# Graph network kernel: ranks before keys, a node table projected and stored by groups, and batch-norm sums added up over tiles before one matmul

## The chip, the core and the metric

One NeuronCore of a Trainium2 chip runs the whole program. The metric is device time in microseconds of one execution; lower is better. The engines named below are TensorE (PE, with its weight loads as PEld), VectorE (DVE), ScalarE (ACT), GpSimd (POOL) and SyncE (SP), which only issues transfers.

## What is computed

Four graph layers follow one another on 3125 nodes with 64 features and 103125 edges whose destinations are sorted; each layer reads `relu(layernorm(x))` and adds its result to `x`. The first three are sums over incoming edges followed by small projections. The last one, with the batch norm behind it, is what the change touches most:

```python
x_i = node_attrs[source]; x_j = node_attrs[target]
z = concatenate([x_i, x_j, edge_attrs], axis=-1)
h = sigmoid(z @ W_f + b_f) * softplus(z @ W_s + b_s)
message = segment_sum(h, source, num_segments=3125)
mean = mean(message, axis=0)
var = mean((message - mean) ** 2, axis=0)
normed = (message - mean) * rsqrt(var + 1e-5) * gamma + beta
return node_attrs + normed
```

## The kernel before

Nodes lie in 25 tiles of 128 (`TILES`), taken four at a time in 7 groups (`GROUPS`, the last group has one tile). Every engine has its own instruction list, written out by hand; the order on an engine is the order of the program, and engines meet only at semaphores. There are six stages.

The head prepares indices. VectorE compares the source tile of every edge with each of 25 tiles (`oh_tile`, line 436) while ScalarE counts them (line 843). VectorE then finds which blocks of edges meet which window of destinations (lines 443 to 459, and TensorE transposes those at line 990), makes the keys (lines 464 to 469) and two low-bit columns (470 to 473), reduces the transposed hits and makes the ranges of the windows (478 to 499), and then, from the counts that TensorE added up (lines 1000 and 1001, semaphore `s_pre`), the rank of each edge in a table ordered by source tile: a first part of 130 columns (`rank_part`, lines 518 to 525, `s_place`), a second part of 676 later. Once the first part is there, GpSimd begins to move edge rows to their rank with 806 indirect transfers (`move`, line 362), with a few other gathers in between. Behind the ranks VectorE goes on to a loop that counts destinations (line 534).

The second stage builds a dense adjacency in `adj` window by window (TensorE line 1026, VectorE line 582). The third runs five passes (`LAYERS`) of matmuls with it (lines 1060 and 1065), the layernorms done by VectorE in `finish_group`, with the square root on ScalarE (`root`, line 905).

The fourth stage projects the nodes for the last layer. After the last layernorm VectorE raises `s_cat`; TensorE transposes a group of nodes (line 1157), ScalarE keeps it (line 934), TensorE multiplies each tile with 256 columns of weights, the bias in row 65 (line 1170), and VectorE copies each tile out (`pq`, line 732). The right half goes to DRAM as `table_q` by five SP transfers (line 313). The left half is split into three bf16 parts `p3` over all 25 tiles at once, by turns between ScalarE (line 939) and VectorE (lines 745 and 751). VectorE also makes `reached`, TensorE sums it (line 1175), and `tile_of` and `tile_at` come out of that (lines 747 and 748).

The fifth stage is the edge loop: 214 turns of four chunks of 128 edges. SP loads four chunks (line 320), GpSimd gathers their `table_q` rows with four indirect transfers (line 393), VectorE compares sources (line 760), TensorE forms the sums (1204, 1207), VectorE adds the gathered rows (772) and forms the messages (783 to 802) with ScalarE, and TensorE scatters them into PSUM (1218). `load` waits for `s_tr` and `s_add`, and a gather waits for the load and for the add two turns earlier.

The tail adds `hs` to `xs` (line 818), copies the messages out of PSUM (822), sums over nodes with 25 matmuls with a matrix of ones (line 1246), subtracts the mean (825), squares (826), sums again with 25 matmuls (1251), and scales, shifts and adds on VectorE (832 to 834) before two SP transfers store the result (330, 331).

Of the kernel before, what the change touches and what calls it, by code (L numbers as in the profile page):

```python
# [6 lines left out]
FEAT = 64  # L7
N_EDGES = 103125
P = 128
TILES = -(-N_NODES // P)  # L10
# [11 lines left out]
PIECES = ((0, 16), (16, TILES))  # L22
ECAT = EDGE_D + 2
# [23 lines left out]
ARENA = 18600  # L47
# [6 lines left out]
def gnn_program(nc, x, src_cols, dst_cols, dst_rows, src_lines, edges, e16, sage_wl, sage_bl, sage_wr, sage_we,  # L54
# [7 lines left out]
    with ExitStack() as ctx:  # L62
# [12 lines left out]
        def views(base, wanted, limit):  # L75
            found, at = {}, 0
            for name, words, dt in wanted:
# [33 lines left out]
                        ("tile_f", COLS, f32), ("rank", COLS, f32), ("at", COLS, f32), ("counts", TILES, f32),  # L111
# [21 lines left out]
                  for b in range(2))  # L133
# [8 lines left out]
                        ("msg", TILES * FEAT, f32), ("pq", TILES * 256, f32), ("zeros", 256, bf16),  # L142
# [3 lines left out]
        pq = M["pq"].rearrange("p (t w) -> p t w", t=TILES)  # L146
# [15 lines left out]
        wpq = sb("wpq", [FEAT + 1, 4 * FEAT], f32)  # L162
        ecat = sb("ecat", [P, TILES, ECAT], f32)
        vecs = sb("vecs", [P, 3, FEAT], f32)
# [44 lines left out]
        s_pq = sem("s_pq"); s_pf = sem("s_pf"); s_pa = sem("s_pa"); s_io3 = sem("s_io3"); s_p3 = sem("s_p3")  # L209
# [10 lines left out]
        s_tile = sem("s_tile"); s_msg = sem("s_msg"); s_sum = sem("s_sum"); s_sq = sem("s_sq"); s_sqs = sem("s_sqs")  # L220
# [43 lines left out]
        def _(sp):  # L264
# [20 lines left out]
            for k, (w, b_row) in enumerate(((wf, bf_), (ws, bs_))):  # L285
                moves += [(wpq[0:64, 64 * k:64 * (k + 1)], w[0:64, :]),
                          (wpq[0:64, 128 + 64 * k:128 + 64 * (k + 1)], w[64:128, :]),
                          (wpq[64:65, 128 + 64 * k:128 + 64 * (k + 1)], b_row)]
            for k, v in enumerate((gcn_b, gamma, beta)):
                moves.append((vecs[:, k, :], v.rearrange("o f -> (o f)").partition_broadcast(P)))  # L290
# [10 lines left out]
            for b in range(2):  # L301
                sp.wait_ge(s_moved[b], 16 * BATCH * (BATCHES // 2))

# [22 lines left out]
            for k in range(FOURS % 4):  # L326
                load(FOURS // 4, k)
            sp.wait_ge(s_fin, 1)
            full = (TILES - 1) * P
            sp.dma_start(out[0:full, :].rearrange("(t p) f -> p t f", p=P), xs[:, 0:TILES - 1, :]).then_inc(s_out, 16)  # L330
            sp.dma_start(out[full:N_NODES, :], xs[0:LAST, TILES - 1, :]).then_inc(s_out, 16)
            sp.wait_ge(s_out, 32)

        @block.gpsimd
        def _(pool):
# [49 lines left out]
            pool.wait_ge(s_pq, 16 * (TILES // 5))  # L385
# [910 lines left out]
```

## Time and profile before

| | us |
|---|---|
| median of 3 runs (lowest to highest) | 2444.13 (2442.55 to 2450.78) |
| the profiled execution's own time | 2440.36 |
| its span, first to last instruction | 2438.6 |

| engine | busy us | share of the span |
|---|---|---|
| TensorE | 1820.5 | 75% |
| TensorE weight loads | 1238.5 | 51% |
| VectorE | 1695.7 | 70% |
| ScalarE | 1188.3 | 49% |
| GpSimd | 1762.6 | 72% |

The profile's shares are averages over six stages that have different limits. Times of rows are counted from the span's start; what lies around the span is 1.8 us.

### The profile page before, as it was taken

To read this page: it belongs to the slowest core of one execution; us is meant where nothing else is said; L and a number is where in the kernel's file an instruction comes from. 1 tells how busy PE (TensorE), PEld (TensorE's weight loads), DVE (VectorE), ACT (ScalarE), POOL (GpSimd) and SP (SyncE) were. 2 spreads that over 40 slices of the span, in tenths; PEclk is the share of its full clock that TensorE was granted. 3 is DMA by queue.
4 is the path that set the end of the run, shared out by engine and by line. 5 is a ranking of instruction groups with operands and counts; after the bars stand their busy time and mean duration, and the time that the engine had idled before them with its cause. 6 is when DMAs were issued, how large, how long until landed. Compare 5 with 4: busy or idle time off the path is not lost.

```text
span 2438.6 us, 50345 instructions
## 1 busy us (share of the span) xinstructions
PE 1820.5 (75%) x12761; PEld 1238.5 (51%) x12841; DVE 1695.7 (70%) x4038; ACT 1188.3 (49%) x2039; POOL 1762.6 (72%) x1731
## 2 busy tenths in 40 slices
PE   1630888888886989999867777777777778777775
PEld 0620444444443555555545556565555556555554
DVE  9999877778776355112367777777777777777764
ACT  3103887878884101000145555555555555555551
POOL 1687777777777777777757777777777777777770
PEclk8555999999998999999857777677777776777765
DMA  8011111111111111111122222222222222222252
GB/s 277 26 38 48 23 24 26 28 26 25 29 25 41 28 28 29 29 27 30 26 64 63 61 62 64 61 63 61 64 62 63 62 62 64 63 61 63 62 55 21
DMA packets 148582, 123.95 MB, mean 51 GB/s; under 512 B 95379, under 2 KB 133507, under 8 KB 148488
## 3 DMA queue, kind: packets, MB, share of 16 engines
q0 software_dynamic: 55184, 73.72, 12.5%
q1 hardware_dynamic: 90088, 48.41, 7.7%
q10 hardware_dynamic: 3216, 0.82, 0.1%
q14 instruction: 66, 0.54, 0.1%
q8 instruction: 28, 0.46, 0.1%
HBM read 91.45 MB, written 31.37 MB: 50 GB/s over the span
## 4 chain that ended last, share of the span: by engine, by line
PE 35%; issue 22%; DVE 18%; POOL 16%; DVEq 6%; DMA 2%; ACT 1%; POOLq 0%; ACTq 0%
POOL adj L393 16%; PE ps L1026 7%; PE ps L1060 6%; PE ps L1065 6%; PE ps L1204 5%; PE ps L1207 3%; DVEq L228 3%; DVE arena L582 3%; DMA adj<-table_q,adj 2%; DVE adj L522 2%; DVE adj L524 1%; PE ps L1106 1%; DVE adj L772 1%; PE ps L1105 1%; PE ps L1189 1%
## 5 line engine op out<-in xcount | busy, mean ns | idle before, releaser
L393 POOL DMA_INDIRECT adj<-table_q,adj x856 | 869.3, 1016 | 299.9 <-issue 266.3
L362 POOL DMA_INDIRECT table_e<-payload,edge_at x806 | 833.2, 1034 | 305.9 <-issue 245.4
L1026 PE MATMUL ps<-arena 128*128 128x288 bf16 (+1 forms) x1911 | 432.1, 353 | 179.3 <-DVE arena L582 153.9
L1204 PE MATMUL ps<-adj 68*128 68x256 f32 x856 | 397.7, 557 | 202.5 <-issue 116.4
L1026 PEld LDWEIGHTS ps<-arena 128*128 128x128 bf16 x1960 | 210.6, 141 | 370.7 <-DVE arena L582 222.7
L1207 PEld LDWEIGHTS ps<-adj 128*128 128x128 bf16 x2568 | 252.7, 127 | 110.3 <-issue 61.7
L772 DVE TENSOR_TENSOR adj<-ps,adj 128x512 f32<-128x512 f32 x214 | 147.9, 691 | 225.8 <-PE ps L1207 140.9
L1207 PE MATMUL ps<-adj 128*128 x2568 | 298.2, 273 | 0.0
L1204 PEld LDWEIGHTS ps<-adj 68*128 68x128 f32 x856 | 173.6, 252 | 231.8 <-issue 212.8
L582 DVE TENSOR_SCALAR arena<-arena 128x800 bf16<-128x800 int16 x588 | 242.4, 442 | 67.4 <-PE ps L1026 42.5
L947 ACT CAST adj<-ps 128x512 bf16<-128x512 f32 x214 | 124.0, 580 | 201.2 <-PE ps L1192 200.9
L965 ACT ACTIVATE adj<-adj 128x256 f32<-128x256 f32 x214 | 89.1, 416 | 256.5 <-DVE adj L785 256.5
L877 ACT ACTIVATE arena<-arena 128x800 bf16<-128x800 int16 x196 | 188.8, 963 | 31.8 <-PE ps L1026 14.9
L1218 PE MATMUL ps<-adj 128*128 128x64 bf16 x2568 | 147.9, 220 | 73.4 <-issue 66.0
L760 DVE SCALAR_TENSOR_TENSOR adj<-adj 128x256 bf16<-128x256 f32 x428 | 188.0, 481 | 10.7 <-issue 10.2
L1218 PEld LDWEIGHTS ps<-adj 128*128 128x128 bf16 x2568 | 134.9, 118 | 114.0 <-issue 104.0
L1060 PE MATMUL ps<-adj,arena 128*128 128x512 bf16 (+1 forms) x846 | 169.9, 356 | 21.6 <-DVE arena L656 19.9
L1065 PE MATMUL ps<-adj,arena 128*65 128x512 bf16 (+1 forms) x875 | 174.8, 353 | 5.9 <-DVE arena L659 5.8
L880 ACT ACTIVATE arena<-arena 128x800 bf16<-128x800 bf16 x196 | 170.7, 871 | 6.2
L676 DVE TENSOR_TENSOR arena<-ps,scale 128x256 f32<-128x256 f32 (+1 forms) x35 | 13.9, 396 | 214.3 <-PE ps L1106 213.9
L955 ACT ACTIVATE adj<-adj 128x512 f32<-128x512 f32 x214 | 135.7, 634 | 30.6 <-DVE adj L772 29.7
L913 ACT COPY arena<-ps 128x512 f32<-128x512 f32 (+1 forms) x35 | 18.6, 531 | 257.2 <-PE ps L1065 257.2
(225 smaller groups left out, 2816.1 us busy)
## 6 DMA issues: line engine op xcount, KB each, us to landing
table_e<-arena SPq DMA_DIRECT2D x1, 14552.0 KB, 48.6
adj<-table_e SPq DMA_DIRECT2D x214, 68.0 KB
payload<-in_edges SPq DMA_DIRECT2D x62, 221.0 KB, 2.5
adj<-table_q,adj POOLq DMA_INDIRECT x856
table_e<-payload,edge_at POOLq DMA_INDIRECT x806
table_q<-adj SPq DMA_DIRECT2D x5, 320.0 KB, 2.3
arena<-in_x ACTq DMA_DIRECT2D x1, 800.0 KB, 5.6
out_x<-arena SPq DMA_DIRECT2D x1, 768.0 KB
```

Source lines behind the costliest of these rows:

```text
L362: g.indirect_dma_start(out=table_e, out_offset=bass.IndirectOffsetOnAxis(ap=at, axis=0), in_=payload[:, b, c, :], in_offset=None).then_inc ...
L393: g.indirect_dma_start(out=pair_of("gq", k % 2, 512)[:, P * c:P * (c + 1)], out_offset=None, in_=table_q, in_offset=bass.IndirectOffsetOnA ...
L582: dve.tensor_scalar(oh_mv[:, k % RING, :], B["iota"], B["key_mv"][:, chunk_of(first, c)], None, ALU.is_equal).then_inc(s_oh, 1)
L760: last = dve.scalar_tensor_tensor(M["oh"][:, 512 * (k % 4) + 256 * h:512 * (k % 4) + 256 * (h + 1)].rearrange("p (c n) -> p c n", c=2), M[ ...
L772: dve.tensor_tensor(pair_of("z", b, 512), bank(4 + 3 * b), pair_of("gq", b, 512), ALU.add).then_inc(s_add, 1)
L877: a.activation(far[:, q, :], B["iota"], ACT.Abs, scale=-1.0, bias=B["key_mv"][:, chunk_of(first, c)]).then_inc(s_far, 1)
L1026: last = mm(adj_acc[b][:, lo:lo + n], low, oh_mv[:, slot, lo:lo + n], start=start, stop=False)
L1060: mm(bank((GROUPS * l + g) % 2, cols(g)), y12[:, l % 2, k, :], A3[:, k, 512 * g:512 * g + cols(g)], start=(k == 0), stop=(k == TILES - 1))
L1065: last = mm(bank(2 + (GROUPS * l + g) % 2)[0:65, 0:cols(g)], y3[:, l % 2, k, 0:65], A3[:, k, 512 * g:512 * g + cols(g)], start=(k == 0), s ...
L1204: mm(bank(4 + 3 * b)[:, P * c:P * (c + 2)], pair_of("et", b, 2 * P)[0:2 * PAYLOAD, P * (c // 2):P * (c // 2 + 1)], w_edge, start=True, sto ...
L1207: last = mm(o, pair_of("oht", b, 512)[:, P * c:P * (c + 1)], M["p3"][:, ds(tiles[c // 2] * (3 * P) + P * part, P)], start=False, stop=(c % ...
L1218: last = mm(ps[:, ds(tiles[c // 2] * FEAT, FEAT)], M["oh"][:, 512 * slot + P * c:512 * slot + P * (c + 1)], pair_of(part, b, 256)[:, FEAT ...
```

## The change

First, in the head, VectorE makes the two low-bit columns, waits for the counts, and makes the first part of the ranks; keys and window ranges come behind that. TensorE sums the counts before it transposes the window ranges, into bank 6 instead of bank 3. Second, the node projection is split: the part for `table_q` (`q`) is made first, a group at a time, kept by ScalarE and stored by seven transfers; a group is transposed as soon as its layernorm is done (`s_hs`). The other part (`p`) follows by groups into banks 4 and 5; VectorE adds its bias (now in `vecs`) as it copies it out, and splits it by groups in turns with ScalarE. SP's wait for the moves stands behind these stores. The square root of the last group stands behind four copies on ScalarE. Third, in the tail VectorE adds up the messages over tiles inside a partition, straight from PSUM, and one matmul sums over partitions; the squares likewise, with a second small matmul for the partly filled last tile. `xs + hs` and the `beta` are added by GpSimd behind its last gather, and the last scaling and the store go in two parts (14 and 11 tiles).

```diff
+HALVES = ((0, 14), (14, TILES))
@@ sync: stores of the table, result @@
-            for b in range(2):
-                sp.wait_ge(s_moved[b], 16 * BATCH * (BATCHES // 2))
             sp.wait_ge(s_wb0, 1)
...
-            for t in range(0, TILES, 5):
-                sp.wait_ge(s_catU, GROUPS + t + 5)
-                sp.dma_start(rows_q[:, t:t + 5, :], pq[:, t:t + 5, P:2 * P]).then_inc(s_pq, 16)
+            for g in range(GROUPS):
+                sp.wait_ge(s_catU, GROUPS + g + 1)
+                sp.dma_start(rows_q[:, tiles_of(g), :], M["q"][:, P * 4 * g:P * tiles_of(g).stop].rearrange(
+                    "p (t w) -> p t w", w=P)).then_inc(s_pq, 16)
+            for b in range(2):
+                sp.wait_ge(s_moved[b], 16 * BATCH * (BATCHES // 2))
...
             sp.wait_ge(s_fin, 1)
+            sp.dma_start(out[0:cut * P, :].rearrange("(t p) f -> p t f", p=P), xs[:, 0:cut, :]).then_inc(s_out, 16)
+            sp.wait_ge(s_fin, 2)
+            sp.dma_start(out[cut * P:full, :].rearrange("(t p) f -> p t f", p=P), xs[:, cut:TILES - 1, :]).then_inc(s_out, 16)
@@ gpsimd, behind the last gather @@
+            g.tensor_tensor(xs, xs, hs, ALU.add).then_inc(s_rest, 1)
+            pool.wait_ge(s_rest, 1)
+            g.tensor_tensor(xs, xs, vecs[:, 2:3, :].broadcast_to([P, TILES, FEAT]), ALU.add).then_inc(s_rest, 1)
@@ vector: head @@
             v.wait_ge(s_in, 32)
+            ... (kb, dlo, kb, dhi: lines 470 to 473 of before)
+            v.wait_ge(s_pre, 1)
+            ... (lines 502 to 514 and rank_part of before)
+            rank_part(slice(0, FIRST), S["base"], 1.0)
             dve.tensor_scalar(ka, dst_i, 5, 7, ALU.logical_shift_right, ALU.logical_shift_left)
...
             v.wait_ge(s_hitT, 1)
@@ vector: projection @@
+            for step in range(GROUPS + 2):
+                if step < GROUPS:
+                    tt = tiles_of(step)
+                    n = tt.stop - tt.start
+                    v.wait_ge(s_po, step + 1)
+                    dve.tensor_tensor(pf[:, tt, :], bank(4 + step % 2, P * n).rearrange("p (t w) -> p t w", w=P),
+                                      vecs[:, 3:5, :]...broadcast_to([P, n, P]), ALU.add).then_inc(s_pb, 1)
+                if 1 <= step <= GROUPS:
+                    tt = tiles_of(step - 1)
+                    v.wait_ge(s_pa, step)
+                    dve.tensor_tensor(pf[:, tt, :], pf[:, tt, :], p3[:, tt, 0, :], ALU.subtract).then_inc(s_pf, 1)
+                if step >= 2:
+                    tt = tiles_of(step - 2)
+                    v.wait_ge(s_pm, step - 1)
+                    dve.tensor_tensor(p3[:, tt, 2, :], pf[:, tt, :], p3[:, tt, 1, :], ALU.subtract).then_inc(s_p3, 1)
+            v.wait_ge(s_io3, 1)
             dve.tensor_scalar(M["reached"][t, :], M["span_no"][t, :], M["begins"][t, :], None, ALU.is_ge).then_inc(s_reach, 1)
...
+            v.wait_ge(s_p3, GROUPS)
+            link(dve.memset(M["zeros"], 0.0))
+            v.sem_inc(s_p3, 1)
@@ vector: tail @@
-            link(dve.tensor_tensor(xs, xs, hs, ALU.add))
             v.wait_ge(s_tile, 1)
-            dve.tensor_copy(M["msg"], ps[:, 0:TILES * FEAT]).then_inc(s_msg, 1)
+            dve.tensor_reduce(bn[:, 2, :], ps[:, 0:TILES * FEAT].rearrange("p (t f) -> p f t", f=FEAT), AX.X, ALU.add).then_inc(s_msg, 1)
             v.wait_ge(s_sum, 1)
...
-            link(dve.tensor_tensor(msg, msg, bn[:, 0:1, :].broadcast_to(wide), ALU.add))
+            link(dve.tensor_tensor(msg, sums, bn[:, 0:1, :].broadcast_to(wide), ALU.add))
-            dve.tensor_tensor(ts, msg, msg, ALU.mult).then_inc(s_sq, 1)
+            link(dve.tensor_tensor(ts, msg, msg, ALU.mult))
+            dve.tensor_reduce(bn[:, 2, :], ts[:, 0:TILES - 1, :].rearrange("p t f -> p f t"), AX.X, ALU.add).then_inc(s_sq, 1)
...
+            v.wait_ge(s_rest, 2)
+            for lo, hi in HALVES:
+                link(dve.tensor_tensor(msg[:, lo:hi, :], msg[:, lo:hi, :], bn[:, 2:3, :].broadcast_to(part), ALU.mult))
+                dve.tensor_tensor(xs[:, lo:hi, :], xs[:, lo:hi, :], msg[:, lo:hi, :], ALU.add).then_inc(s_fin, 1)
@@ scalar @@
+            keep_turned(0)
+            keep_turned(1)
             for g in range(GROUPS):
+                keep_q(g)
+                if g + 2 < GROUPS:
+                    keep_turned(g + 2)
+                if g == 1:
+                    root(tiles_of(GROUPS - 1), 1)
...
+            for step in range(GROUPS + 1):
+                if step < GROUPS:
+                    act.wait_ge(s_pb, step + 1)
+                    a.copy(p3[:, tt, 0, :], pf[:, tt, :]).then_inc(s_pa, 1)
+                if step:
+                    act.wait_ge(s_pf, step)
+                    a.copy(p3[:, tt, 1, :], pf[:, tt, :]).then_inc(s_pm, 1)
@@ tensor @@
+            pe.wait_ge(s_counts, 1)
+            mm(bank(6)[:, 0:TILES], ones[:, :], S["counts"], start=True, stop=True)
+            mm(bank(6)[:, 64:64 + TILES], E["before"], S["counts"], start=True, stop=True).then_inc(s_pre, 1)
             pe.wait_ge(s_ext, 1)
...
+            turn_nodes(0)
+            turn_nodes(1)
             for g in range(GROUPS):
                 pe.wait_ge(s_catS, GROUPS + g + 1)
+                if g >= 4:
+                    pe.wait_ge(s_catU, GROUPS + g - 3)
+                node_rows(g, bank(g % 4), 1).then_inc(s_catO, 1)
+                if g + 2 < GROUPS:
+                    turn_nodes(g + 2)
+            for g in range(GROUPS):
+                if g >= 2:
+                    pe.wait_ge(s_pb, g - 1)
+                node_rows(g, bank(4 + g % 2), 0).then_inc(s_po, 1)
+            pe.wait_ge(s_catU, 2 * GROUPS)
             pe.sem_inc(s_tr, 4)
...
-            for t in range(TILES):
-                last = mm(bank(6, FEAT), ones[:, :], msg[:, t, :], start=(t == 0), stop=(t == TILES - 1))
-            last.then_inc(s_sum, 1)
+            mm(bank(6, FEAT), ones[:, :], bn[:, 2, :], start=True, stop=True).then_inc(s_sum, 1)
...
+            mm(bank(7, FEAT), ones[:, :], bn[:, 2, :], start=True, stop=False)
+            mm(bank(7, FEAT), ones[0:LAST, :], ts[0:LAST, TILES - 1, :], start=False, stop=True).then_inc(s_sqs, 1)
```

In `node_rows` each tile of a group takes one matmul of 128 weight columns, 64 rows deep.

## Rows read from the trace of the kernel before

**Rows 1.** Windows by stage: stretch, length, busy time by engine, clock, DMA share, GB/s.

```profile
0.00:242.00 242.00, 66.48 (x850) 61.90 (x853) 228.35 (x336) 61.28 (x157) 145.50 (x133) 0.58 0.32 98
1245.00:2395.00 1150.00, 859.67 (x7266) 670.34 (x7264) 865.56 (x2134) 651.75 (x1285) 860.13 (x852) 0.72 0.26 61
2395.00:2439.00 44.00, 22.95 (x116) 22.38 (x116) 15.35 (x15) 1.08 (x2) 0.00 (x0) 0.50 0.08 19
```

**Rows 2.** Groups by line of the edge loop: busy, mean ns, idle before it.

```profile
L393 POOL DMA_INDIRECT adj<-table_q,adj x852 | 860.4, 1010 | 279.6 <-issue 265.4 <-DVE adj L772 14.2
```

**Rows 3.** Timeline of the head: start, duration, engine, line, operation, idle before.

```profile
31.53 0.19 ACT L843 ACTIVATION_READ_ACCUMULATOR adj<-adj 128x1 f32 x1
31.53 4.97 PE L990 MATMUL ps<-ident,adj 101*98 101x101 f32 x32 [31.53 <-DVE adj L459]
35.67 0.58 DVE L470 TENSOR_SCALAR adj<-adj 128x808 int32<-128x808 int32 x1
38.13 1.91 DVE L478 TENSOR_REDUCE ext<-ps 98x2 f32<-98x808 f32 x2
41.02 0.62 PE L1000 MATMUL ps<-adj,ones 128*128 128x25 f32 x2
44.38 0.18 DVE L503 TENSOR_SCALAR adj<-ps 128x25 f32<-128x25 f32 x1
69.00 2.13 POOL L362 DMA_INDIRECT table_e<-payload,edge_at  x1 [60.53 <-DVE edge_at L525]
```

**Rows 4.** Chain that ended last, node projection: start, length, what; one group.

```profile
1205.18 3.41 PE ps L1170 x8
1208.59 0.85 PE ps L1157 x4
```

**Rows 5.** Timeline around the node projection, all engines.

```profile
1197.56 0.21 ACT L905 ACTIVATE stat<-stat 128x4 f32<-128x4 f32 x1 [3.66 <-DVE stat L643]
1205.22 0.58 ACT L934 COPY arena<-ps 64x512 f32<-64x512 f32 x1 [1.15 <-PE ps L1157]
1214.43 0.25 POOL L383 IOTA adj<- 128x128 int32 x1
1231.38 0.43 DVE L742 TENSOR_SCALAR adj<-adj 25x428 f32<-25x428 int32 x1
1231.43 26.10 SPq L320 DMA_DIRECT2D adj<-table_e  x6
1231.86 1.79 PE L1175 MATMUL ps<-adj,ones 25*128 25x428 f32 x2 [1.72 <-DVE adj L742]
1234.57 3.49 POOL L393 DMA_INDIRECT adj<-table_q,adj  x1 [19.45 <-DMA adj<-table_e]
1240.14 3.49 DVE L751 TENSOR_TENSOR adj<-adj 128x3200 bf16<-128x3200 f32 x1 [1.65 <-ACT adj L939]
1240.88 3.57 POOL L393 DMA_INDIRECT adj<-table_q,adj  x1 [0.30 <-issue]
```

**Rows 6.** Windows of TensorE alone: stretch, length, busy, granted clock, DMA share, GB/s.

```profile
1220.00:1230.00 10.00, 10.00 (x27) 0.50 0.26 79
```

**Rows 7.** Timeline of the end of the edge loop and of the tail.

```profile
2383.43 0.94 POOL L393 DMA_INDIRECT adj<-table_q,adj  x1 [0.30 <-issue]
2390.61 0.69 DVE L772 TENSOR_TENSOR adj<-ps,adj 128x512 f32<-128x512 f32 x1 [2.62 <-DMA adj<-table_q,adj]
2396.55 1.82 DVE L818 TENSOR_TENSOR arena<-arena 128x1600 f32<-128x1600 f32 x1
2400.28 10.93 PE L1246 MATMUL ps<-adj,ones 128*128 128x64 f32 x50 [2.60 <-DVE adj L822]
2415.24 11.12 PE L1251 MATMUL ps<-arena,ones 128*128 128x64 f32 x50 [4.04 <-DVE arena L826]
2433.36 0.38 SPq L330 DMA_DIRECT2D out_x<-arena  x1
```

**Rows 8.** Timeline of the head again: an instruction of GpSimd that is no transfer.

```profile
5.66 2.03 POOL L348 IOTA arena<- 128x1024 int16 x1
```

More of the change, by code:

```diff
@@ L284, in _ @@
                       (wcat[81:82, :], sage_bl)]
[L285 to L289, printed above, removed]
+            for k, w in enumerate((wf, ws)):
+                moves += [(wpq[:, 64 * k:64 * (k + 1)], w[0:64, :]),
+                          (wpq[:, 128 + 64 * k:128 + 64 * (k + 1)], w[64:128, :])]
+            for k, v in enumerate((gcn_b, gamma, beta, bf_, bs_)):
                 moves.append((vecs[:, k, :], v.rearrange("o f -> (o f)").partition_broadcast(P)))
@@ L415, in _ @@
             dve.memset(w12[:], 0.0)
-            dve.memset(wpq[64:65, :], 0.0)
             link(dve.memset(w3[:], 0.0))
@@ L463, in _, with rank_part @@
             src_i, dst_i, ka, kb = S["src_i"], S["dst_i"], S["ka"], S["kb"]
+            link(dve.tensor_scalar(kb, dst_i, P - 1, None, ALU.bitwise_and))
+            link(dve.tensor_copy(S["dlo"], kb))
+            link(dve.tensor_scalar(kb, dst_i, 7, None, ALU.logical_shift_right))
+            link(dve.tensor_copy(S["dhi"], kb))
+            v.wait_ge(s_pre, 1)
+            total, earlier = bank(6)[:, 0:TILES], bank(6)[:, 64:64 + TILES]
+            link(dve.tensor_scalar(S["spans"], total, float(SPAN - 1), None, ALU.add))
+            link(dve.tensor_copy(S["spans_i"], S["spans"]))
+            link(dve.tensor_scalar(S["spans_i"], S["spans_i"], SPAN.bit_length() - 1, None, ALU.logical_shift_right))
+            link(dve.tensor_copy(S["spans"], S["spans_i"]))
+            link(dve.tensor_scalar(S["spans"], S["spans"], 1.0, None, ALU.max))
+            link(dve.tensor_tensor_scan(S["upto"], S["spans"], ones[:, 0:TILES], 0.0, ALU.add, ALU.mult))
+            link(dve.tensor_tensor(span0[:], S["upto"], S["spans"], ALU.subtract))
+            link(dve.tensor_scalar(S["base"], span0[:], float(SPAN), -1.0, ALU.mult, ALU.add))
+            link(dve.tensor_tensor(S["base"], S["base"], earlier, ALU.add))
+            link(dve.tensor_tensor(S["last"], S["base"], S["counts"], ALU.add))
+            link(dve.tensor_scalar(S["last"], S["last"], -1.0, -1.0, ALU.mult, ALU.add))
+            rank, at = S["rank"], S["at"]
+            def rank_part(part, init, sign):
+                n = part.stop - part.start
+                every = ones[:, 0:1].broadcast_to([P, n])
+                for t in range(TILES):
+                    link(dve.tensor_tensor_scan(rank[:, part], oh_tile[:, t, part], every, init[:, t:t + 1],
+                                                ALU.add, ALU.mult))
+                    link(dve.copy_predicated(at[:, part], oh_tile[:, t, part].bitcast(i16), rank[:, part]))
+                dve.tensor_scalar(edge_at[:, part], at[:, part], sign, None, ALU.mult).then_inc(s_place, 1)
+            rank_part(slice(0, FIRST), S["base"], 1.0)
             dve.tensor_scalar(ka, dst_i, 5, 7, ALU.logical_shift_right, ALU.logical_shift_left)
@@ L997, in _ @@
             last.then_inc(s_extT, 1)
-            pe.wait_ge(s_counts, 1)
-            mm(bank(3)[:, 0:TILES], ones[:, :], S["counts"], start=True, stop=True)
-            mm(bank(3)[:, 64:64 + TILES], E["before"], S["counts"], start=True, stop=True).then_inc(s_pre, 1)
             dlo2, dhi2 = (S[k].rearrange("p (b n c) -> p b n c", b=2, c=BLOCK) for k in ("oh_dlo", "oh_dhi"))
```

124 lines of the change are left out of this document (42 added, 82 removed).

## The prediction

> **What bounds the kernel now.** I read the windows by stage first, then the chain that ended last, then the timelines of the three places that the change touches. The head and the tail are chains of single engines: VectorE is busy 228.35 of the head's 242 us, and in the tail's 44 us no engine is busy for long beside another; the clock there is 0.50, the lower level of 1.2 GHz [rows 1]. The edge loop takes 1150 us, and GpSimd sets its pace: its gathers are 860.4 us of work and wait 265.4 us for nothing but their own issue, together 1125.8 us or 98% of the stage, and only 14.2 us for VectorE [rows 2]. So the loop keeps its length whatever happens ahead of it, and a loop that starts earlier ends earlier by as much. What counts is: does the chain of VectorE get longer in the head, when can the loop begin, and how long is the tail.
>
> **The head.** Before, VectorE is never idle while TensorE transposes the hits: that takes 4.97 us from 31.53, to 36.50, and VectorE meanwhile makes keys and low-bit columns, until 38.13 [rows 3]. Now only the low-bit columns stand there, 38.13 - 35.67 = 2.46 us, so VectorE is through at 31.5 + 2.46 = 33.96 and waits for the counts. ScalarE's last count is in at 31.53 + 0.19 = 31.72, but TensorE takes the sums behind the transposes: two pairs of matmuls, of which one pair is 0.62 us, overlapped about 1.0 in all [rows 3]. They are ready at about 37.5. VectorE idles 3.5 us. The keys (35.67 - 31.5 = 4.2 us) and the window ranges (44.38 - 38.13 = 6.25 us, one short wait for TensorE included) are not removed but stand behind the ranks, so the rest of the VectorE chain is unchanged in length: the head ends **3.5 us later** (0.6 of it unsure, by the overlap of the sums). What it buys is an earlier first move: 69.00 before [rows 3], less 4.2 + 6.25 and plus 3.5, so from about 62.2, or a little later if the edge rows are not loaded. That is 5 to 7 us for GpSimd's moves, which end at 1214.43 [rows 5] and would end at about 1208. I price this at nothing: in the changed program the loads of the loop wait for `s_tr`, raised behind the `p` products at 1227 (below), so the moves end with 18 us in hand. If that cover went, the gain would be the whole 5 to 7 us.
>
> **The node projection**, in times of the trace of before; the 3.5 us are added at the end. Before, one group costs 3.41 us of products and 0.85 us of transposes [rows 4], 7 groups in series with VectorE's copies; then come the bf16 parts over all tiles, by turns, which end with line 751 at 1240.14 + 3.49 = 1243.63 [rows 5]. Now ScalarE is free behind the square root of the sixth group at 1197.56 + 0.21 = 1197.77, and one copy of 0.58 [rows 5] lets TensorE start the products at 1198.4; the transposes of two groups were made before. A tile takes half the columns, 3.41 / 8 = 0.43 us, and the transposes of a group 0.85 [rows 4]. TensorE is the slower side: 25 x 0.43 + 17 x 0.85 / 4 = 14.3 us, so `q` is done at 1212.7. ScalarE's two copies per group (1.2 us) fit under a group's 2.56. The square root of the last group stands behind four copies, at about 1204.5; its group is transposed only at about 1210, so this delay is covered. Seven stores, of which six lie under the products, replace five; the queue of SP holds nothing else there, as its wait for the moves stands behind them.
>
> The `p` products of the first group are done 1.75 us later, at 1214.6. From there VectorE sets the pace: three operations of 128x512 a step, 0.69 each [rows 7], and 0.04 between them, so 2.2 us. Two steps of one and two operations, four of three, and three with the small last group come to 14.8 us: parts done at 1229.4. Behind them, in series now, stand `reached` (0.43), TensorE's sum (1.79, from 1231.86) [rows 5], three operations for `tile_of`, `tile_at` and the lane (about 1.4, by line 742's 0.43 on as many columns), and a small memset with its handoffs (0.5): 4.1 us. Sources can be compared from 1233.5, where before it was from 1243.63: **10.1 us earlier**, or 6.6 with the 3.5 us of the head.
>
> Can GpSimd follow? TensorE's last `p` group waits for VectorE's add of the fifth, at 1223.0, so `s_tr` comes at 1223.6 + 3.5 = 1227.1. Before, load to first gather is 1234.57 - 1231.43 = 3.14 us [rows 5], so gathers begin at 1230.3, against 1234.57. Eight gathers at about 1.3 us [rows 2] end at 1241, and the third turn waits for the first add anyway, which moves with the comparison of sources. In bounds: nothing is gained below 0 (if every step of the parts pays 1.5 us more of handoffs between engines, 7 x 1.5 = 10.5 us, which no row shows), and 17 us are gained at the full clock (a rival, below).
>
> **The clock.** TensorE stood at granted 0.50, the level of 1.2 GHz, through 10.00 us in which it was busy for 10.00 with the old products [rows 6]; I take that level for all products here. The Trainium skill, "TensorE: Matmul & The Clock Gate", section "What's actually happening", says that activity releases the throttle; the row speaks against it for these products. By the page the stage would be 7 us shorter still.
>
> **The tail.** From the end of the last message at 2396.55 [rows 7] the program before needs 2433.36 - 2396.55 = 36.8 us to the first store. After, in us from there: the scatter and closing matmuls (1.1, now seen because line 818 no longer covers them); a sum over tiles of 1600 elements from PSUM (1.85, like line 478, 1.91 for two of 808 [rows 3]); one matmul instead of 25, 2 of 50 instructions: 10.93 / 50 = 0.22 each [rows 7], with a fixed 0.2 it is 0.65; the scaled mean (0.26); subtract and square, 1.86 each like line 818 [rows 7]; the sum of squares (1.8); two matmuls (1.05); variance, root, reciprocal and gamma (1.4, kept); scaling and adding in two parts, 1.1 + 1.1 + 0.9 + 0.9. Sum 15.9, so **20.9 us less**. The last store has 10 tiles instead of 24. Before, 2438.6 - 2433.36 = 5.2 us follow the issue; if that went with the size, 3 us are saved, if it is fixed, none; I take 1.5. No row has a sum that jumps between tiles; if it ran at half pace both cost 3.6 us more together, and I take the rows' pace, since reads of PSUM and of SBUF cost alike in them.
>
> GpSimd's two additions are new. No row shows one. From below stands line 818, 1.82 us for the same on VectorE [rows 7]; the slowest plain GpSimd instruction took 2.03 for 1024 elements [rows 8], which gives 3.2 for 1600 and 6.3 if two inputs count twice. I take 3.2, the nearest to a GpSimd row. They start behind the last gather, 2383.43 + 0.94, and are waited for only 13 us into the tail, at 2409: hidden, even at 6.3 each. But they meet VectorE's last messages. That the two engines shut each other out is seen: the gather at 1240.88 took 3.57 instead of 0.94, until line 751 (two operands in SBUF) had ended at 1243.63 [rows 5, 7]. If it holds the other way, the first addition keeps VectorE off from 2384.7 to 2387.9 and the second from 2388.4 to 2391.6; behind that 2.2 us of messages and gates are due before line 772, which slips from 2390.61 [rows 7] to 2393.8: **3.2 us** lost. At 1.82 nothing is lost (VectorE idles 2.62 there), at 6.3 it is 9.3. The Trainium skill, "SBUF — State Buffer", section "Who interferes with whom", says that VectorE with two SBUF inputs and a GpSimd instruction that reads SBUF block each other for a whole instruction, whoever came first; the trace shows one direction. Its "GPSIMD Engine Reference", section on elementwise cycle accounting, has 4497 ns for an addition of 2048, so 3.5 us here as an estimate; the sum would lose 3.8 by it, and without the rule nothing.
>
> **Sum.** +3.5 (head) - 10.1 (projection) - 20.9 - 1.5 (tail) + 3.2 (additions) = -25.8 us. The profiled execution took 2440.36 us, so 2414.6; the median shown is 2444.13, 3.8 above it, and the forecast for a median is 2444.1 - 25.8 = **2418.3 us**.
>
> **The rivals.** *Full clock in the projection* (chance 0.15). For it: TensorE comes from the layers' long products and now has work almost at once. Against: a gap of some 2 us until the first copy, and rows 6. A group would take 1.4 us, ScalarE's copies then being the slower side: 5.5 us off `q`, 0.9 off the first `p` group, 0.9 off line 1175: 7.3, so 2411.0. This is what the page on the gate gives.
> *The head costs nothing* (0.06), if the sums overtake the transposes: 2414.8. Nothing in the program order allows it.
> *The projection doesn't start the loop sooner* (0.10): handoffs of 1.5 us a step; 2428.4. For it: each step crosses to ScalarE and back twice. Against: line 1175 began 0.05 us behind line 742 [rows 5].
> *Additions at 6.3 us and jumping sums at half pace* (0.10): 6.1 + 3.6 more, 2428.0.
> *The loop falls into a slower phase* (0.04): GpSimd's gathers are stretched when they meet VectorE's operations, mean 1010 ns against 940 for a free one [rows 2, 7]. A start with other offsets could settle with more meetings. It eats all the gain from 25.8 / 852 = 30 ns more per gather, and at a mean of 1060 the kernel takes 2418.3 + 42.6 = 2460.9, slower than before. Against: the same waits tie the engines in every turn, so the phase should not remember its start.
>
> **How the numbers follow.** The forecast has 0.55 with a range of its own of 2411 to 2426 (0.6 of the head, 7 of the projection's handoffs, 3.6 of sums, 1.5 of the store, most of 0 to 6 for the additions). With full clock and the cheap head below, and half of the two dear cases above, 2408 to 2430 leaves out under 0.2. About 0.3%, 7.3 us, is what a measurement of this kernel can tell from no change. Slower by more needs the phase (0.04); within it needs both dear cases together (0.03); faster has 0.93.
>
> **What would show it.** VectorE idle for 3 to 4 us ahead of the first rank; the first move at 62 to 64; the moves' end near 1208 and no load waiting for it; products of 128 columns at 0.43 us and granted 0.50; line 751's counterpart done near 1233 and the first gather near 1230; the loop as long as before, with a mean gather of 1010 ns; GpSimd's additions at about 3 us each and a late last add of rows; a tail of 16 to 17 us from the last message to the last store. I am wrong if the loop's length changes by more than 5 us or if the additions stretch the last turns by more than 9.

## The result, and the profile after

The changed kernel takes 2421.7 us (median of 5 runs, 2420.3 to 2428.2) where the kernel before takes 2442.55 in the same comparison: a ratio of 0.9918, with a 95% interval of 0.9900 to 0.9936, or 20.85 us less. The forecast was 2418.3, with 25.8 us less. The profiled execution took 2423.04 us, with a span of 2420.3. The total is near the forecast, but its terms are not: one of them, the price of the additions on GpSimd, was nearly four times too small, the tail brought less than forecast, and a gain that was never priced made up for most of both.

Windows by stage of the changed kernel (columns as in [rows 1]; the stages begin and end a little elsewhere):

```profile
0.00:242.00 242.00, 65.25 (x848) 60.73 (x849) 221.37 (x332) 59.86 (x156) 148.59 (x128) 0.57 0.33 98
1236.00:2382.00 1146.00, 853.83 (x7217) 662.63 (x7216) 857.28 (x2123) 648.49 (x1274) 868.71 (x855) 0.72 0.26 62
2382.00:2421.00 39.00, 9.06 (x76) 6.79 (x74) 27.44 (x33) 7.30 (x13) 9.02 (x4) 0.50 0.25 28
```

In the same 242 us of the head VectorE is busy 7 us less (221.37 against 228.35): two waits that the trace of before does not have, 3.71 and 3.36 us in the rows below, come to as much. In the loop GpSimd is busy for nearly all but the gaps between its own instructions, as before. The tail has shrunk, and GpSimd, which did nothing there, now works in it: 7.2 of its 9.02 us are the two additions, the rest the last two gathers.

The head of the changed kernel, from its timeline (start, duration, engine, line, operation, idle before):

```profile
9.85 6.79 DVE L441 TENSOR_SCALAR adj<-adj 128x806 bf16<-128x806 int16 x24
31.57 0.40 PE L1029 MATMUL ps<-adj,ones 128*128 128x25 f32 x2 [0.43 <-ACT adj L857]
32.30 0.18 DVE L476 TENSOR_SCALAR adj<-ps 128x25 f32<-128x25 f32 x1 [3.71 <-PE ps L1030]
67.69 2.01 POOL L365 DMA_INDIRECT table_e<-payload,edge_at  x1 [59.22 <-DMA payload<-in_edges]
161.10 2.30 POOL L365 DMA_INDIRECT table_e<-payload,edge_at  x1 [0.30 <-issue]
228.46 3.49 DVE L562 TENSOR_TENSOR adj<-adj 128x6400 int16<-128x6400 int16 x1 [3.36 <-ACT adj L883]
```

The first row is one that the forecast passed over. `tile_f`, the tile number of every edge's source, is a 16-bit integer after the change (neither the text nor the excerpt of the diff ahead of the prediction says so), and a compare takes 6.79 / 24 = 0.28 us. Before, with 32-bit numbers, it took 12.29 / 25 = 0.49:

```profile
9.56 12.29 DVE L436 TENSOR_SCALAR adj<-adj 128x806 bf16<-128x806 f32 x25
```

So VectorE is 5 us ahead when it goes idle for the 3.71 us that were forecast, and the idle ends with ScalarE's counts, not with the transposes. The first move comes at 67.69 and not at 62 to 64: it waits for its edge rows. Single moves then take 2.30 us in the second part of the ranks, and VectorE waits 3.36 us at line 562 for rows that GpSimd gathered late; no such wait is in the trace of before.

Around the node projection (same columns; [rows 5] are the rows of before):

```profile
1202.98 2.08 PE L1199 MATMUL ps<-wpq,adj 64*128 64x128 f32 x8 [3.05 <-ACT adj L941]
1204.98 1.06 PE L1194 MATMUL ps<-ident,arena 128*64 128x128 f32 x4
1217.31 13.16 PE L1199 MATMUL ps<-wpq,adj 64*128 64x128 f32 x60
1229.18 0.68 DVE L749 TENSOR_TENSOR adj<-adj 128x512 f32<-128x512 f32 x1
1230.98 0.68 DVE L749 TENSOR_TENSOR adj<-adj 128x512 f32<-128x512 f32 x1
1231.33 0.25 POOL L386 IOTA adj<- 128x128 int32 x1
1232.99 12.54 SPq L320 DMA_DIRECT2D adj<-table_e  x5
1234.59 0.42 DVE L755 TENSOR_SCALAR adj<-adj 25x428 f32<-25x428 int32 x1
1235.86 0.97 POOL L396 DMA_INDIRECT adj<-table_q,adj  x1 [3.83 <-DMA adj<-table_e]
1238.83 1.69 DVE L771 SCALAR_TENSOR_TENSOR adj<-adj 128x256 bf16<-128x256 f32 x4 [0.29 <-PEq L1225]
```

Sources are compared from 1238.83 (1243.90 before), so the projection has become shorter. But the moves end at 1231.33 (line 386 stands behind them) instead of 1214.43, and only then, at 1232.99, does SP issue the first load of the loop. The `p` products had let it go at 1230.47. The first gather is at 1235.86, later than the 1234.57 of [rows 5].

The granted clock there, from the windows of TensorE alone (columns as in [rows 6]), and the group of the loop's gathers (columns as in [rows 2]):

```profile
1220.00:1230.00 10.00, 10.00 (x49) 0.50 0.17 46
```

```profile
L396 POOL DMA_INDIRECT adj<-table_q,adj x855 | 869.7, 1017 | 281.1 <-issue 267.5 <-DVE adj L783 9.8 <-DMA adj<-table_e 3.8
```

Products are at the granted 0.50, that is 1.2 GHz, as taken. A gather takes 1017 ns in the mean, 7 more than in [rows 2]. From the first gather to the last it is 1147.3 us (1148.9 before). But the first and the fourth gather of before took 3.49 and 3.57 us [rows 5]; from the fifth on it is 1142.3 us against 1138.7, so the loop itself is 3.6 us longer.

The tail (columns as in [rows 7]):

```profile
2383.17 0.95 POOL L396 DMA_INDIRECT adj<-table_q,adj  x1 [0.30 <-issue]
2384.15 3.58 POOL L405 TENSOR_TENSOR arena<-arena 128x1600 f32<-128x1600 f32 x1
2384.76 3.27 DVE L804 TENSOR_TENSOR adj<-adj 128x256 f32<-128x256 f32 x1
2387.81 3.62 POOL L407 TENSOR_TENSOR arena<-arena,vecs 128x1600 f32<-128x1600 f32 x1
2388.12 3.46 DVE L807 CAST adj<-adj 128x256 bf16<-128x256 f32 x1
2393.42 0.68 DVE L783 TENSOR_TENSOR adj<-ps,adj 128x512 f32<-128x512 f32 x1
2399.00 0.43 DVE L813 TENSOR_TENSOR adj<-adj 128x256 bf16<-128x256 f32 x1
2400.52 1.82 DVE L832 TENSOR_REDUCE bn<-ps 128x64 f32<-128x1600 f32 x1 [1.09 <-PE ps L1285]
2407.10 2.72 DVE L838 TENSOR_REDUCE bn<-arena 128x64 f32<-128x1536 f32 x1
2416.77 0.38 SPq L333 DMA_DIRECT2D out_x<-arena  x1
```

The last gather stands where it stood (2383.17 against 2383.43 in [rows 7]); from it to the end it is 2420.3 - 2383.17 = 37.1 us instead of 2438.6 - 2383.43 = 55.2. So in this pair of traces the whole gain shows in the tail, and what the head and the projection gained is gone by the last gather. That is what had to be explained.

### The profile page after: what moved, and what is told of

Its sections match the earlier page's. It is cut to its first block, busy times and chain, and to the rows that moved or that the text cites. A ratio compares the mean times of both kernels' runs of the same rounds, so it can differ in the third digit from the quotient of the medians.

```text
span 2420.3 us, 50282 instructions
## 1 busy us (share of the span) xinstructions
PE 1801.7 (74%) x12717; PEld 1218.1 (50%) x12797; DVE 1685.5 (70%) x4031; ACT 1197.0 (49%) x2058; POOL 1789.4 (74%) x1733
## 4 chain that ended last, share of the span: by engine, by line
PE 29%; POOL 25%; issue 23%; DVE 10%; DVEq 5%; DMA 3%; SPq 2%; ACT 1%; POOLq 0%; ACTq 0%
POOL adj L396 20%; PE ps L1060 8%; PE ps L1094 6%; PE ps L1099 6%; POOL table_e L365 4%; DVEq L228 3%; DVE arena L587 3%; PE ps L1249 2%; SPq L291 2%; DMA adj<-table_q,adj 2%; PE ps L1252 2%; POOL adj L373 1%; PE ps L1140 1%; PE ps L1139 1%; DVE arena L598 1%
## 5 line engine op out<-in xcount | busy, mean ns | idle before, releaser
L396 POOL DMA_INDIRECT adj<-table_q,adj x856 | 870.7, 1017 | 281.4 <-issue 267.8
L365 POOL DMA_INDIRECT table_e<-payload,edge_at x806 | 848.5, 1053 | 304.6 <-issue 245.1
```

What stands on the lines that cost most here:

```text
L365: g.indirect_dma_start(out=table_e, out_offset=bass.IndirectOffsetOnAxis(ap=at, axis=0), in_=payload[:, b, c, :], in_offset=None).then_inc ...
L396: g.indirect_dma_start(out=pair_of("gq", k % 2, 512)[:, P * c:P * (c + 1)], out_offset=None, in_=table_q, in_offset=bass.IndirectOffsetOnA ...
```

## The experiments

Each kernel was timed against the kernel before on the same chip; a difference below is between these medians. Its interval is some 2 to 4 us to either side, and the difference of two such differences is good to about 5.

**The three parts alone, and the change without its head.** First explanations: theory A, that slow moves in the new head hold the loop back; theory B, that the loop gives an earlier start back by its own pace. The tail alone is the last part of the diff (the batch norm on VectorE, TensorE and SP, and these lines on GpSimd):

```diff
             gather(FOURS // 4, 1)
+            g.tensor_tensor(xs, xs, hs, ALU.add).then_inc(s_rest, 1)
+            pool.wait_ge(s_rest, 1)
+            g.tensor_tensor(xs, xs, vecs[:, 2:3, :].broadcast_to([P, TILES, FEAT]), ALU.add).then_inc(s_rest, 1)
```

> The kernel before with the new tail alone (sums over tiles on VectorE, one matmul for each, the two additions of rows on GpSimd, the output in two parts). Both theories: the loop up to the last gather is untouched; from the last gather to the end 37 us instead of 55, so 18 us less than the kernel before. If the additions did not hold VectorE up, 21 less.

Measured: 2433.99 against 2444.78, 10.8 us less where both theories had 18. From the last gather to the end it is 2432.2 - 2395.25 = 37.0 us, just as expected. But the last gather is 11.8 us later than in the trace of before, in a kernel of which no line ahead of it was touched:

```profile
L397 POOL DMA_INDIRECT adj<-table_q,adj x856 | 875.9, 1023 | 295.3 <-issue 270.1 <-DVE adj L779 13.7 <-DMA adj<-table_e 11.5
L366 POOL DMA_INDIRECT table_e<-payload,edge_at x806 | 840.9, 1043 | 305.6 <-issue 245.4 <-DVE edge_at L532 60.2
```

These are the groups by line of that kernel, over its whole span: gathers of 1023 ns in the mean and moves of 1043. The kernel before has 1016 and 1034:

```profile
L393 POOL DMA_INDIRECT adj<-table_q,adj x856 | 869.3, 1016 | 299.9 <-issue 266.3
L362 POOL DMA_INDIRECT table_e<-payload,edge_at x806 | 833.2, 1034 | 305.9 <-issue 245.4
```

The new tail slows down what runs ahead of it. The medians put the loss at 55.2 - 37.0 - 10.8 = 7.4 us; the trace of before is of an execution that was 4.4 us faster than the median here, and that is the rest of the 11.8.

The projection alone is the middle of the diff (`node_rows`, `keep_q`, the `p` steps, the stores by group), with the head and the tail of before.

> The kernel before with the new node projection alone (old head, old tail). Theory A (the moves of edge rows, slowed in the head, release the loop in the changed kernel and eat the projection's gain): here the moves end near 1214 as before, p is done near 1230, sources are compared from about 1234.5 instead of 1243.9, the first gather comes near 1230, and the time falls by about 9 us. Theory B (the edge loop gives an earlier start back by its own pace, mean gather 1017 instead of 1010 ns): the start is as early, but the last gather stays within 3 us of 2383.4, and the time does not change.

Measured: 2434.06 against 2444.78, 10.7 less. The first gather is at 1230.18, the moves end at 1220.04, and first and last gather lie 1148.4 us apart (1148.9 before). Theory B has fallen: an earlier start of the loop is kept.

The head alone takes the new order and the 16-bit `tile_f`:

```diff
-                        ("tile_f", COLS, f32), ("rank", COLS, f32), ("at", COLS, f32), ("counts", TILES, f32),
+                        ("tile_f", COLS // 2, i16), ("rank", COLS, f32), ("at", COLS, f32), ("counts", TILES, f32),
...
+            rank_part(slice(0, FIRST), S["base"], 1.0)
             dve.tensor_scalar(ka, dst_i, 5, 7, ALU.logical_shift_right, ALU.logical_shift_left)
...
-            rank_part(slice(0, FIRST), S["base"], 1.0)
```

> The kernel before with the new head alone (ranks first, keys and ranges behind them, tile numbers kept as 16-bit integers). Theory A: VectorE's second part of the ranks meets the moves in a dear phase (2.3 us instead of 1.0 for single moves), row gathers are landed 5 us later, VectorE waits about 3 us for the comparison of rows, the layers end about 4 us later, the moves end near 1231; time 4 to 5 us more than before. If the dear phase comes from the new node projection's addresses or from the run, not from the head: time 1 to 5 us less than before, since the compares of tile numbers are 5 us cheaper and the idle behind them is 3.7.

Measured: 2444.31 against 2444.78, no difference (the interval is 2.2 us to either side). Theory A's 4 to 5 us more don't come, and of the 1 to 5 us less of the other case only 0.5 are seen; nor does VectorE wait for the gathered rows there. The new head alone does not bring the dear phase of the second part of the ranks.

The change with the old head:

> The changed kernel with the old head: keys and ranges ahead of the ranks, tile numbers kept as 32-bit floats. Theory A: 27 us less than before (18 tail, 9 projection), so 6 to 7 faster than the changed kernel. Theory B: 18 to 20 less, as the changed kernel.

Measured: 2424.44 against 2444.78, 20.3 less. That is as theory B has it, though B fell above, and less by 1 us than the tail and the projection alone add up to (21.5). So theory A is out too, and what the tail alone had lost, the whole change loses as well.

**What slows the gathers.** I sorted all durations of the gathers in each trace. Undisturbed ones make up the lower half, so the lower quartile tells their length. It is 0.952 us in the three kernels that have the new tail (changed kernel, tail alone, old head) and 0.944 or 0.945 in the three that lack it. For the moves it is 0.967 against 0.958 or 0.959. Theory C: it comes from the additions on GpSimd. The test puts one addition of 128x1 into the kernel before, at the very end of GpSimd's program, where nobody reads its result; a second kernel has `g.memset(spot[:], 0.0)` there instead:

```diff
             gather(FOURS // 4, 1)
+            g.tensor_tensor(spot[:], ident[:, 0:1], ident[:, 1:2], ALU.add)
```

> The kernel before with one more GpSimd instruction behind the last gather: an addition of 128x1 into a spare tile that nobody reads. Theory C (a GpSimd addition anywhere in the program makes each of its indirect DMAs some 8 ns longer, as the medians of the three kernels with the new tail show against the three without): undisturbed gathers 0.952 us instead of 0.944 to 0.947, moves 0.967 instead of 0.959, the loop 852 x 7 ns = 6 us longer, the time 5 to 8 us more than before. Theory D (the 8 ns come from the run, the chip or addresses): 0.945 and 0.959, no change of time.

> The same with a memset of 128x1 in place of the addition. Theory C, if it is the arithmetic: gathers 0.945 us, no change of time. If any further kind of GpSimd instruction does it: 0.952 and 5 to 8 us more, as with the addition. Theory D: no change.

Measured: 2448.81 with the addition and 2443.38 with the memset, against 2443.79 for the kernel before: 5.0 us more (ratio 1.0019, 1.0010 to 1.0028), and none. The end of GpSimd's timeline, first with the addition, then with the memset:

```profile
2392.55 0.95 POOL L394 DMA_INDIRECT adj<-table_q,adj  x1 [0.30 <-issue]
2393.80 0.95 POOL L394 DMA_INDIRECT adj<-table_q,adj  x1 [0.30 <-issue]
2394.78 0.20 POOL L403 TENSOR_TENSOR spot<-ident 128x1 f32<-128x1 f32 x1
```

```profile
2384.19 0.94 POOL L394 DMA_INDIRECT adj<-table_q,adj  x1 [0.30 <-issue]
2385.43 0.94 POOL L394 DMA_INDIRECT adj<-table_q,adj  x1 [0.30 <-issue]
2386.37 0.12 POOL L403 MEMSET spot<- 128x1 f32 x1
```

An instruction of 0.20 us that runs behind everything costs 5 us: the lower quartile is 0.952 for the gathers and 0.967 for the moves with the addition, and 0.944 and 0.958 with the memset. The moves end over a thousand microseconds ahead of the addition, so it is not its execution that slows them, but that the program contains it. Below, the toll is this lengthening. Theory D (run, chip or addresses) has fallen.

Which instructions do it? Two more of 128x1 in the same place, in a kernel each: the addition of a constant, and a copy.

```diff
             gather(FOURS // 4, 1)
+            g.tensor_scalar(spot[:], ident[:, 0:1], 1.0, None, ALU.add)
```

```diff
             gather(FOURS // 4, 1)
+            g.tensor_copy(spot[:], ident[:, 0:1])
```

> The kernel before with one more GpSimd instruction behind the last gather, an addition of a constant to 128x1, one tensor operand. If any GpSimd arithmetic on tensors carries the 8 ns: undisturbed gathers 0.952 us, time 5 us more than before. If only an operation of two tensors does: 0.945, no change.

> The same with a plain copy of 128x1. If reading a tensor is what matters: undisturbed gathers 0.952 us, time 5 us more than before. If it is arithmetic or two operands: 0.945, no change.

Measured: 2445.07 with the constant (0.5 us less, no difference) and 2452.90 with the copy (7.3 us more, ratio 1.0024, 1.0014 to 1.0033), against 2445.60; the lower quartiles are 0.944 and 0.958 with the constant, 0.952 and 0.967 with the copy. So neither rule that I had offered holds: it is not arithmetic (the copy does none) and not the reading of a tensor (the constant is added to one). An addition of two tensors and a copy bring the toll, a memset, an `iota` and an operation with a constant don't. Why is open.

**The additions on VectorE.** They go where VectorE idles for 10.7 us in the changed kernel, ahead of the first `p` addition:

```diff
-            g.tensor_tensor(xs, xs, hs, ALU.add).then_inc(s_rest, 1)
...
             link(dve.tensor_reduce(M["begins"][t, :], M["own"][t, :], AX.X, ALU.add))
+            link(dve.tensor_tensor(xs, xs, hs, ALU.add))
+            link(dve.tensor_tensor(xs, xs, vecs[:, 2:3, :].broadcast_to([P, TILES, FEAT]), ALU.add))
```

> The changed kernel with its two additions of rows on VectorE, in its idle time of 10.7 us ahead of the first p addition, and none on GpSimd. Theory C: gathers back at 0.945 us, the loop 6 us shorter, the moves' end 3 to 6 us earlier (806 x 8 ns less, up to 3.6 more where the additions shut GpSimd out), VectorE no longer held behind the last gather (3.1 us): 9 to 13 us less than the changed kernel, 30 to 34 less than the kernel before. Theory D: 3 us less than the changed kernel.

Measured: 2410.6 against 2443.79, 33.2 less (ratio 0.986, 0.9845 to 0.9875); the changed kernel had 20.85 less. From the timeline of this version:

```profile
161.13 0.96 POOL L365 DMA_INDIRECT table_e<-payload,edge_at  x1 [0.30 <-issue]
1209.42 1.83 DVE L736 TENSOR_TENSOR arena<-arena,vecs 128x1600 f32<-128x1600 f32 x1
1215.88 0.25 POOL L386 IOTA adj<- 128x128 int32 x1
1226.15 15.94 SPq L320 DMA_DIRECT2D adj<-table_e  x5
1229.12 2.17 POOL L396 DMA_INDIRECT adj<-table_q,adj  x1 [12.54 <-DMA adj<-table_e]
2374.15 0.94 POOL L396 DMA_INDIRECT adj<-table_q,adj  x1 [0.31 <-issue]
2382.18 0.41 DVE L803 TENSOR_TENSOR adj<-adj 128x256 f32<-128x256 f32 x1
```

The moves end at 1215.88, 15.5 us earlier than in the changed kernel, and the loads start at 1226.15 with the moves 10 us in hand: the cover that the forecast had counted on is back, and the first gather, at 1229.12, is a microsecond off the forecast 1230.3. Against the changed kernel, by the spans (2420.3 and 2408.3), 12.0 us are won: 1235.86 - 1229.12 = 6.7 at the start of the loop, 1147.3 - 1145.0 = 2.3 in it, and 37.1 - (2408.3 - 2374.15) = 3.0 in the tail, where lines 804 and 807 are no longer held.

How 9 ns a move become 15.5 us: 806 moves by 9 ns are 7.3. The remainder came with the phase. In the second part of the ranks VectorE repeats a scan (1.63 to 1.69 us) and a predicated copy (0.91) every 2.6 to 2.7 us, and a pair of GpSimd's transfers, 0.96 + 0.30 + 1.10 + 0.30, fits into that. In the changed kernel several took 2.30, so only one fitted (161.10 above, 161.13 here). The scans that these two transfers meet, first in the changed kernel, then here:

```profile
161.00 1.62 DVE L495 TENSOR_TENSOR_SCAN adj<-adj,ones 128x676 f32<-128x676 bf16 x1
```

```profile
161.04 1.68 DVE L492 TENSOR_TENSOR_SCAN adj<-adj,ones 128x676 f32<-128x676 bf16 x1
```

The one transfer starts 100 ns behind its scan, the other 84, and over all traces the length goes with this distance. In the fourteen traces together, from 157 to 224 us, 347 transfers start within 0.4 us behind such a scan: 296 of them, all up to 98 ns behind it, take 0.94 to 1.01 us, and 51, all from 97 ns on, take 2.24 to 2.32. The median start is 90 ns behind the scan in the five kernels with the toll and 80 in the nine without. So a few ns more on each transfer push the next one over that edge more often: between 150 and 212 us, 9 transfers took over 1.9 us in the changed kernel, 7 in each of the four other kernels with the toll (they have the old head), and 3 to 6 in the nine without it. Of the 15.5 us, 6.4 arise there, between the 40th and the 80th transfer (128 to 195 us). No run set the phase by itself; the step from the toll to the phase is read from these starts and counts.

**The head, on this better ground.** Three more kernels have the additions on VectorE: the new order with 32-bit `tile_f`, the old order with it, and the old order with 16-bit `tile_f`.

> The version with the additions on VectorE and the new order in the head, but with the tile numbers as 32-bit floats again, as before the change. Theory of the forecast (the new order costs 3.5 us of idle VectorE, and the 16-bit compares, which the forecast did not price, hid that): VectorE is through with the low bits near 34 instead of 28.6 and idles 3 to 4 us for the sums until about 37, ranks and layers are 4 to 5 us later, time 4 to 5 us more than with 16-bit numbers, near 2415. Rival: ScalarE's counts set the sums at 32.3 as with 16-bit numbers, VectorE then idles hardly at all, and the time is within 2 us of 2410.6.

> The same additions on VectorE with the old head, order and 32-bit tile numbers. Theory of the forecast: VectorE never idles there, and the 25 compares take 12.3 instead of 7.1 us, so it is 5 us slower than the version with the old order and 16-bit numbers, near 2411.5, and 3.5 faster than the new order with 32-bit numbers. Rival: the head's order is worth nothing either way, and both versions with 32-bit numbers agree.

> The same, but with the old order in the head (keys and ranges ahead of the ranks) and only the tile numbers as 16-bit integers. In the old order VectorE has work under the transposes of the hits, so the 5.2 us that the 25 compares save should stay saved: VectorE reaches the second part of the ranks about 4 us earlier than before, the layers end at about 1186 instead of 1190. The loop then begins at the moves' end, near 1222. Theory C: 3 to 6 us less than the kernel with the new head order, 33 to 40 less than the kernel before. If the moves release the loop and the old order starts them no earlier: the same as with the new order.

Measured, as difference to the kernel before on the same chip:

| order in the head | 32-bit `tile_f` | 16-bit `tile_f` |
|---|---|---|
| old | 2415.87: -29.7 | 2406.53: **-37.3** |
| new | 2419.21: -26.4 | 2410.60: -33.2 |

The new order costs 3.3 and 4.1 us, read down the columns; the 16-bit compares give 7.6 and 6.8, read along the rows. By its interval the 3.3 could be nothing; that the order costs time with 32-bit numbers rests on the idle time below, which is 3.02 us and ends with TensorE's sums, as forecast. With that the rivals have fallen. The compares give more than the 5.2 us that I had expected: the first gather moves from 1230.36 to 1223.25 with the old order and from 1234.01 to 1229.12 with the new, so 7.1 and 4.9; where the 2 us more come from was not followed. Order and compares together make the new head worth 33.2 - 29.7 = 3.5 us here, but only 0.5 alone, and 20.85 - 20.3 = 0.5 in the changed kernel; the intervals cover the difference. The idle of VectorE with 32-bit numbers and the new order, and the same place with 16-bit numbers and the old order, from their timelines:

```profile
36.82 0.18 DVE L473 TENSOR_SCALAR adj<-ps 128x25 f32<-128x25 f32 x1 [3.02 <-PE ps L1028]
```

```profile
32.90 1.91 DVE L480 TENSOR_REDUCE ext<-ps 98x2 f32<-98x808 f32 x2
```

The second has no wait: VectorE goes on from the low bits to the keys and to line 480 (478 in [rows 3], at 38.13), 5.2 us earlier than before. This version, the new projection and tail with the additions on VectorE and only the 16-bit numbers from the new head, is the fastest here: 2406.53 us, a ratio of 0.9839 (0.9826 to 0.9853) to the kernel before.

## Why the prediction was near, and where it was wrong

Its sum, term by term, with what the runs gave in its place:

| term | forecast | measured | from |
|---|---|---|---|
| head, order | +3.5 | +3.3, +4.1 | columns of the table above |
| head, 16-bit compares | not priced | -6.8, -7.6 | rows of it |
| projection | -10.1 | -10.7 | the projection alone |
| tail without the additions | -22.4 | -19.0 (traces: -20.9) | old head, additions on VectorE, less the projection: -29.7 + 10.7; from the last gather to the end 34.3 against 55.2 |
| additions on GpSimd | +3.2 | +12.4 | changed kernel against additions on VectorE: -20.85 + 33.2 |
| sum | -25.8 | -20.8 | new order: 3.3 - 6.8 - 10.7 - 19.0 + 12.4 |

The measured terms lead from kernel to kernel and so add up by construction; each is good to some 4 or 5 us. The price of the additions hangs on the head: with the old one it is 29.7 - 20.3 = 9.4 us.

- **The head's order** was right in kind and size: 3.02 us of idle with 32-bit numbers, 3.5 forecast. In the changed kernel itself the 3.71 us of idle look like a hit, but they end with ScalarE's counts at 31.5 and start 5 us earlier than supposed. *"The rest of the VectorE chain is unchanged in length"* was wrong: `tile_f` stood in the diff as a changed type, and I costed only what had moved. The first move at 62 to 64 was wrong as well: it waits for the edge rows, which I had named as a doubt and given no time.
- **The projection** came to its sum with two sizes off that cancel, which is luck. The pace of products was right: in the row at 1217.31 they are 60 instructions, two a tile, so 30 tiles in 13.16 us, or 0.44 us a tile where 0.43 was forecast. But the sum had no time for the change from products to transposes and back (0.35 us from the last start of the one to the first of the other, where 0.21 lie between two starts of the same): a group came every 2.99 us (1202.98, 1205.97, 1208.97) and not every 2.56, and `q` took 16.6 us, not 14.3. Against that the steps of `p` took 1.80 us, not 2.2, as adjacent operations of 0.68 overlap by 0.08, and all of them 13.0 us, not 14.8. The clock was 0.50, as [rows 6] had it, in windows in which TensorE was busy throughout; the full-clock rival didn't come.
- **The failed step** is the price of the additions: *"3.2 us lost"*, in the tail only. The tail's part of it was right, to the place: line 804 was held for 3.27 us and line 807 for 3.46, and from the last gather to the last addition of rows it is 10.25 us where it was 7.18. What I had not thought of is that GpSimd's own transfers get longer. With that fell two other steps that built on the old lengths: *"moves end with 18 us in hand"* (they ended last and let the loads go) and a loop with a mean gather of 1010 ns (1017, and 3.6 us more from the fifth gather on). *"If that cover went"* was priced in the wrong direction, as a gain of 5 to 7 us and not as moves that hold the loop back.
- **What the price was drawn from.** The Trainium skill, "SBUF — State Buffer", section "Who interferes with whom", has VectorE with two SBUF inputs and a GpSimd instruction that reads SBUF lock each other out for a whole instruction, whoever came first. The trace agrees, and shows the direction that was missing: line 804 took 3.27 us beside GpSimd's first addition. The cast of line 807 was held too, 3.46 us beside the second; it is an operation that the section counts among those that can take the shared ports. From the 4497 ns for an addition of 2048 in the Trainium skill, "GPSIMD Engine Reference", section on elementwise cycle accounting, came the estimate of 3.5 us per addition; 3.58 and 3.62 were measured. The 9 us that I missed lie elsewhere, in the lengths of GpSimd's transfers.
- **The tail** from the last message to the store of the last tiles is 2416.77 - 2399.43 = 17.3 us, 15.9 forecast. 0.9 of the 1.4 is line 838: a sum that jumps between tiles takes 2.72 us out of SBUF where the one out of PSUM (line 832) takes 1.82. I had taken the same pace for both. What follows the last stores fell by 1.7 us (1.5 forecast).

So the range held by luck: 7 us of unpriced gain covered part of 9 us of unpriced loss and of the 1.5 to 3.4 us that the tail brought less. The mechanism of the largest miss was in none of the rivals.

## What to carry to other kernels

Where GpSimd sets the pace with many small transfers, give it no new kind of instruction without comparing the undisturbed length of one transfer before and after: 8 ns are invisible in a mean that clashes blur, but stand out in the lower quartile, and 1700 times 8 ns are 14 us, of which a single addition of 0.20 us cost the kernel 5. Price every line of a diff, a changed type too, and not only what is moved. And where a step is covered by slack, ask what lengthens the covering chain, since a releaser that was 18 us early can end last.

## What the hardware showed that I had not expected

- One GpSimd addition of two tensors or one copy, 128x1 and last in the program, makes its indirect DMAs longer throughout the kernel: gathers from 0.944 to 0.952 us, moves from 0.958 to 0.967 (lower quartiles). The kernel takes 5.0 us more with the addition and 7.3 with the copy. A memset and an addition of a constant don't do it. The cause behind it was not found.
- While GpSimd adds, even a VectorE cast with one operand is held: 3.46 us instead of 0.29 (line 807).
- VectorE's sum over tiles takes 2.72 us for 1536 elements from SBUF and 1.82 for 1600 from PSUM, both with a stride of one tile.
- The same GpSimd transfers take 0.96 or 2.30 us beside the same VectorE scan, by their start: up to 98 ns behind the scan's start they took 0.94 to 1.01 us, from 97 ns on 2.24 to 2.32 (347 transfers of fourteen traces).
